# Order of the product with the states, the second half of the queries and the result's transposes in the queries' steps

**Trace summary.** How to read it: one execution, slowest core, us unless ns; L and a number is a source line. 1 busy time by engine, 2 the same in 40 slices (tenths; PEclk the granted TensorE clock), 3 DMA queues, 4 the chain that set the end, 5 groups by cost and what they waited for, 6 DMA issues and landing times.

```text
span 1794.3 us, 26167 instructions
## 1 busy us (share of the span) xinstructions
PE 1663.1 (93%) x9056; PEld 849.7 (47%) x9056; DVE 983.1 (55%) x1940; ACT 513.7 (29%) x671; POOL 464.4 (26%) x424
## 2 busy tenths in 40 slices
PE   7999999999999999999999999999996699999960
PEld 3454444444455544445555554444443355545520
DVE  6666877856667633468784655443435323333328
ACT  4442332323335521033331224311111122222210
POOL 2212111148844447700000000022222122222112
PEclk9999999999999999999999999999997799999985
DMA  6210110134301024301123676746656767687444
GB/s 241 75 48 24 48 47 24 47 129 142 118 28 44 24 87 149 118 30 47 58 86 119 216 256 249 258 160 221 211 210 238 274 203 208 177 290 244 83 106 176
DMA packets 72351, 247.33 MB, mean 138 GB/s; under 512 B 11968, under 2 KB 12224, under 8 KB 72256
## 3 DMA queue, kind: packets, MB, share of 16 engines
q1 hardware_dynamic: 47920, 173.77, 27.1%
q0 software_dynamic: 24336, 72.29, 14.0%
HBM read 166.03 MB, written 79.99 MB: 137 GB/s over the span
## 4 chain that ended last, share of the span: by engine, by line
PE 73%; DVE 7%; POOL 7%; DMA 6%; issue 4%; ACT 2%; DVEq 0%; SPq 0%; ACTq 0%; POOLq 0%
PE ps L822 12%; PE ps L823 12%; PE ps L824 12%; POOL bucket_rows L625 5%; PE ps L1070 5%; PE ps L1217 3%; PE ps L832 2%; PE ps L1218 2%; PE ps L1219 2%; PE ps L1159 2%; PE ps L1158 2%; PE ps L1049 2%; PE ps L1054 2%; PE ps L1233 2%; PE ps L1231 2%
## 5 line engine op out<-in xcount | busy, mean ns | idle before, releaser
L822 PE MATMUL ps<-wslot,act_hi 128*128 128x512 f16 x1280 | 488.8, 382 | 8.9 <-DVE wslot L1533 3.6
L823 PE MATMUL ps<-wslot,act_hi 128*128 128x512 f16 x1280 | 488.7, 382 | 0.0
L824 PE MATMUL ps<-wslot,act_lo 128*128 128x512 f16 x1280 | 488.2, 381 | 0.0
L824 PEld LDWEIGHTS ps<-wslot,act_lo 128*128 128x128 f16 (+1 forms) x1280 | 126.0, 98 | 153.4 <-issue 4.1
L822 PEld LDWEIGHTS ps<-wslot,act_hi 128*128 128x128 f16 (+1 forms) x1280 | 126.0, 98 | 151.1 <-issue 7.0
L823 PEld LDWEIGHTS ps<-wslot,act_hi 128*128 128x128 f16 (+1 forms) x1280 | 125.9, 98 | 140.5 <-issue 3.3
L625 POOL DMA_INDIRECT bucket_rows<-pay,idx x157 | 174.4, 1111 | 51.8 <-issue 45.1
L618 POOL TENSOR_TENSOR nrm<-ssq,half_pow 128x8 f32<-128x8 f32 x40 | 77.2, 1930 | 237.6 <-DVE ssq L1781 237.3
L789 POOL DMA_INDIRECT sums<-yo,sum_i x27 | 42.9, 1590 | 257.2 <-DVE yo L2157 240.9
L1533 DVE SCALAR_TENSOR_TENSOR wslot<-stage,wslot 128x1024 f16<-128x1024 f32 (+1 forms) x72 | 84.9, 1221 | 12.0 <-ACT wslot L1275 11.8
L1275 ACT ACTIVATE wslot<-stage 128x1024 f32 (+1 forms) x72 | 72.0, 1045 | 58.4 <-DMA stage<-in_weights 58.4
(11 more groups left out here) (324 smaller groups left out, 2809.8 us busy)
## 6 DMA issues: line engine op xcount, KB each, us to landing
stage<-in_weights SPq DMA_DIRECT2D x72, 512.0 KB, 4.3
expert_slots<-expert_w SPq DMA_DIRECT2D x8, 4096.0 KB, 18.1
z_prep_in<-in_weights SPq DMA_DIRECT2D x20, 512.0 KB, 5.0
expert_w<-z_prep_out SPq DMA_DIRECT2D x20, 512.0 KB, 2.9
f_prep_in<-in_weights SPq DMA_DIRECT2D x18, 512.0 KB, 9.4
expert_w<-f_prep_out SPq DMA_DIRECT2D x18, 512.0 KB, 5.3
agg_prep_in<-in_weights SPq DMA_DIRECT2D x16, 512.0 KB, 6.6
expert_w<-agg_prep_out SPq DMA_DIRECT2D x16, 512.0 KB, 5.9
```

Source lines behind the costliest of these rows:

```text
L822: pe.matmul(ps[:, b, :], lh, w_at(s, pos, 0, 0, 512), start=(pos == 0), stop=False)
L823: pe.matmul(ps[:, b, :], lh, w_at(s, pos, 1, 0, 512), start=False, stop=False)
L824: m = pe.matmul(ps[:, b, :], ll, w_at(s, pos, 0, 0, 512), start=False, stop=(pos == KC - 1))
```

**Old kernel.**

- Time, median of 3 runs: 1788.21 us (1785.4 to 1788.72)
- The profiled execution's own time: 1795.83 us
- Its span: 1794.3 us
- TensorE matmuls busy: 1663.1 us, 93%
- VectorE busy: 983.1 us, 55%
- ScalarE busy: 513.7 us, 29%
- GpSimd busy: 464.4 us, 26%
- Chain that ended last, by engine: PE 73%, DVE 7%, POOL 7%, DMA 6%, issue 4%, ACT 2%
- First and last product with the states start at: 508.5 and 633.5 us of the span

**Task.**

```python
q = x + x @ Wq.T + bq                      # per node, 1024 channels
q = silu(q) + 0.5
q = q / (norm(q, axis=-1, per head) + 1e-06)
state = jnp.prod(states, axis=0)           # 64 x 64 per head, made before
out = jnp.einsum('bhnd,bhde->bhne', q, state)
out = (out - mu) * rsqrt(var + 1e-05) * ln_g + ln_b
out = out @ Wo.T + bo
```

**Modification.** On TensorE the product with the states moves from behind the first half of the queries to behind the second half, and the result's transposes, which stood behind the product, now stand between the two halves, ahead of it. On VectorE the eviction of the second half moves from the end of the step to the place ahead of the normalisation of the result. No instruction is added or removed, and the waits of each piece stay as they were.

```diff
@@ TensorE, q_body
                     nodes_unit([0], hi, lo, [0], DIAG[0]).then_inc(S["q_ready0"], 1)
+                if at(3, T + 3):
+                    pe.wait_ge(S["o_normed"], c - 2)
+                    if at(4, T + 3):
+                        pe.wait_ge(S["lnT_f"], c - 3)
+                    transposes(6, lnx).then_inc(S["lnT_ready"], 1)
+                if at(0, T):
+                    if at(1, T):
+                        pe.wait_ge(S["q_biased1"], c)
+                    nodes_unit([1], hi, lo, [1], DIAG[1]).then_inc(S["q_ready1"], 1)
                 if at(2, T + 2):
...
                     m.then_inc(S["o_ready"], 1)
-                if at(3, T + 3):
-                    pe.wait_ge(S["o_normed"], c - 2)
-                    if at(4, T + 3):
-                        pe.wait_ge(S["lnT_f"], c - 3)
-                    transposes(6, lnx).then_inc(S["lnT_ready"], 1)
-                if at(0, T):
-                    if at(1, T):
-                        pe.wait_ge(S["q_biased1"], c)
-                    nodes_unit([1], hi, lo, [1], DIAG[1]).then_inc(S["q_ready1"], 1)
@@ VectorE, q_body
                                              ALU.add, ALU.mult).then_inc(S["q_normed"], 1)
+                if at(0, T):
+                    evac(1)
                 if at(2, T + 2):
                     dve.wait_ge(S["o_ready"], c - 1)
...
                                       ln_hi[:, :, ds(c * P - 3 * P, P)], ALU.subtract).then_inc(S["lnT_lo"], 1)
-                if at(0, T):
-                    evac(1)
```

**Forecast.** In the queries' steps the VectorE-ScalarE-GpSimd wait chain (14.2 us) and nearly full TensorE (13.5 without idle) bound together. TensorE's 6.3 us of waits less 1.5 gives 4.8: 1788.2 - 4.8 = 1783.4 us, range 1779.5 to 1788.0.

**After the run.** New time over old: 0.9961, so close to no change.

The changed kernel takes 1783.97 us (median of 20 runs, 1779.63 to 1788.81) against 1789.3 us (20 runs) for the kernel before beside it. The ratio is 0.9961, 95% interval 0.9949 to 0.9973: faster by 0.39%, about 7 us by the ratio, with 4.8 to 9.1 us as its interval; the two medians lie 5.3 us apart. The profiled execution took 1782.43 us.

What follows compares the result with a forecast made beforehand.

Steps and rivals of the forecast that it cites:

- VectorE's chain falls to 12.0 us a step: Queries' steps: evicting the second half before normalisation runs ScalarE's trip beside it; the chain loses 2.2 us from 14.2.
- The gain is TensorE's idle time, and not the 2.2 us that the loop loses.: Queries' steps: TensorE's 13.5 us then set the step, so only its idle time before the product goes, about 1.1 us.
- 6.3 us of TensorE's waits in front of the product, less 1.5 that stay, makes 4.8.: Product with the states: eight waits total 6.3 us; about 1.5 stays in the last step, lacking a second half; gain 4.8.
- The gain reaches the end, since the next stage's loads start behind the last ln_lo: Stage's end: the last ln_lo moves with the change, so the 4.8 us should reach the kernel's end, 1783.4 us.
- The product has the second half as cover for qT_lo: Queries' steps on TensorE: the second half, 5 us, runs before the product and covers the making of qT_lo.
- The way to the other side: Normalisation behind the whole step's TensorE work: 1 us over 13.5 in eight steps, 14.5 each, kernel 1790.5 us; slower 0.08.

**Why the prediction was right, point by point.**

The prediction was 1783.4 us, 4.8 us less than before; measured are 1783.97 us and a ratio of 0.9961 (0.9949 to 0.9973). The mechanism held; the size of the idle time that goes away was put too low. That the time itself came out within 0.6 us is in part luck: the forecast starts from 1788.2 us, the median of three runs, where the 20 runs beside the changed kernel have 1789.3. A base that was 1.1 us too low and a gain that was put too small pull the forecast in opposite directions.

**The main cause.** Before, a loop through VectorE, ScalarE and GpSimd (evict the second half, Silu, Square, sum of squares, square root, scale the queries, normalise the result, evict again) took 14.2 us a step, and TensorE's own work 13.5. The change takes ScalarE's part out of the loop, and the step falls to TensorE's 13.45 us. With ScalarE's Silu cut to 64 of 1024 columns and the order of the kernel before, the step fell to the same 13.45 us and the kernel to 0.9976 (0.9966 to 0.9987) of its time; with the same cut on the changed kernel the step stayed at 13.46 us. That shows both ends: the loop through ScalarE set the step before, and TensorE sets it now.

**"VectorE's chain falls to 12.0 us a step", from 14.2 less ScalarE's 2.2.** Right. In the changed kernel VectorE waits for TensorE twice a step, and two steps in a row show 1.03 + 0.79 and 0.23 + 0.85 us: on average 1.45 us of 13.45, which leaves 12.0.

```profile
577.99 0.69 DVE L1821 SCALAR_TENSOR_TENSOR qb<-ps,bq_bc 128x512 f32<-128x512 f32 x1 [1.03 <-PE ps L824]
...
579.47 1.29 DVE L1553 BATCH_NORM_STATS2 stats<-ps 128x6 f32<-128x512 f32 x2 [0.79 <-PE ps L964]
```

(The changed kernel's timeline; the number in brackets is the idle time before the instruction.)

**"The gain is TensorE's idle time, and not the 2.2 us that the loop loses."** Right, and this kept the forecast from being three times too large: 2.2 us in each of eight steps would be 17.6 us.

**"6.3 us of TensorE's waits in front of the product, less 1.5 that stay, makes 4.8."** This term was mis-sized: 6.21 us left the stage. The first seven of the eight waits add to 3.93 us, but the seven steps that hold them became 99.32 - 94.17 = 5.15 us shorter, from the queries' transposes to those of seven steps later. The missing 1.22 us is 0.17 us per wait. The profile counts idle time from the shown end of a matmul, 0.38 us behind its start, while in a full pipeline the next starts 0.215 us behind it. The kernel before, the last two matmuls in front of a product with the states:

```profile
577.16 0.38 PE L823 MATMUL ps<-wslot,act_hi 128*128 128x512 f16 x1
577.38 0.38 PE L824 MATMUL ps<-wslot,act_lo 128*128 128x512 f16 x1
```

That product began at 578.71, shown as a wait of 0.95 us; 578.71 - 577.38 - 0.215 = 1.115 us were lost. The Trainium skill, "Perfetto Trace Analysis", section "Tensor Engine Instruction (MATMUL, LD_WEIGHTS)", says that the end of a matmul in the profile is estimated, from the instruction's size and an SBUF delay, and not observed; the 0.17 us per wait here agree with that. The last two steps gave 0.17 and 0.89 us. The prediction left a wait in the last step only, but the one ahead of it has no second half either. There the kernel before (first line) waits 0.74 us for the last eviction of the second half and not in front of the product; the changed kernel (second line) waits in front of the product instead:

```profile
616.35 0.38 PE L822 MATMUL ps<-wslot,ln_hi 128*128 128x512 f16 x1 [0.74 <-issue]
613.68 0.23 PE L962 MATMUL ps<-st_hi,qT_hi 128*128 128x128 f16 x1 [0.55 <-DVE qT_lo L1830]
```

In the last step the result's transposes now fill part of the wait: 2.38 us have become 1.44, close to the 1.5 us that the prediction left.

**"The gain reaches the end, since the next stage's loads start behind the last ln_lo" (VectorE's last instruction of the stage, the low part of the normalised result).** In the traces the chain goes from this ln_lo to the load of `xin` within 0.3 us, before and after. That the gain reaches the end is supported by five comparisons rather than one. The stage's length in the trace, from the first queries' transposes to the last result's transposes, less the 142.25 us of before, was -6.2 us for the changed kernel, +5.4 with TensorE's new order alone, +12.9 with VectorE's alone (some 3.4 of it the lower clock), -4.0 with the short Silu in the old order and -6.2 with it in the new one. Over about 1790 us these are 0.9965, 1.0030, 1.0072, 0.9978 and 0.9965; the timed ratios are 0.9961, 1.0028, 1.0075, 0.9976 and 0.9956.

**"The product has the second half as cover for qT_lo" (the low part of the transposed queries, which the product needs).** True of the new schedule, but not what gains. With TensorE's new order alone the step stayed at 14.3 us and the kernel was slower, 1.0028 (1.0018 to 1.0038): TensorE was idle 4.87 us at the end of the loop, until VectorE had normalised and evicted, and then ran at the lower clock. With VectorE's new order alone TensorE waited 1.9 us for qT_lo in a step of 15.5 us, 1.0075 (1.0058 to 1.0091). Each half alone costs, and only both together gain: an early eviction needs an early second half, and an early second half gains nothing while its eviction stands last.

**The way to the other side,** VectorE's work serial behind the whole step's TensorE work, did not come about: VectorE is done with the sum of squares, the scaling and the eviction before the product ends, and then waits for it 0.79 to 0.85 us.

Of the 13.4 us between the two profiled spans only 6.2 belong to the change. 2.95 us are the clock in the stretch 485 to 500 us, 0.77 in the kernel before and 1.00 in the changed one; the changed kernel with the short Silu had 0.77 there too and the same step. Another 3.8 us lie behind the stage, where over 60 us the clock was 0.63 in the kernel before and 0.69 in the changed one, and 0.4 us lie ahead of it. How much of the 3.8 us the clock makes was not worked out.

**What to carry to other kernels.**

When the chain shows a loop through several engines and the matrix engine beside it has little idle time, the gain of shortening the loop is that idle time, not what the loop loses; measure it from start to start of equal matmuls in two steps. When an order is changed on two engines, look at each alone too: the consumer's place on one engine must follow the producer's place on the other, and the last iteration, where a later stage reuses the same bank, has waits of its own.

Two profiles of one run each differ by clock and by chance in other stages; the length of the changed stage between two fixed instructions says more than the spans.

**What the runs showed of the hardware.**

TensorE's granted clock at the same place differs between runs. Behind the same wait of 2.8 us at the stage's start it was 0.77, 0.89 or 1.00 over 485 to 500 us. At 0.77 the matmuls of 512 columns came every 0.43 us for about 6 us, where otherwise every 0.215 us, and this cost 2.95 us. After an idle time of 2.38 us at the stage's end the clock stayed at 1.00 in the kernel before (632 to 636 us) and fell in two other traces: to 0.58 (624 to 628 us) with the short Silu in the old order, and to 0.67 (639.9 to 644 us) with VectorE's new order alone. That last trace also has a fall, to 0.68 over 534 to 538 us, behind one of its waits of 1.9 to 2.0 us; it cost about 1.7 us. After 4.64 us without work, in TensorE's new order alone, it was 0.52.

The Trainium skill, "TensorE: Matmul & The Clock Gate", section "Back-to-back issue gap", gives two spacings for a matmul of 512 columns at the full clock: about 216 ns for the bare gap and about 131 ns for a stream with its weight loads. The traces here, all of them streams with a weight load for each matmul, agree with the first: 577.38 - 577.16 = 0.22 us. For 128 columns they show 0.055 to 0.06 us, not the 81 ns that the section gives for a stream (24 matmuls from 578.71 to 580.06 us). The measurement decides here: the bare gap is the spacing of these streams.
